# Attention and routed feed-forward on one core: the projection is rounded first in a unit, packed rows are 4 KB, and the bias of the values is added at the end

### What does this kernel compute?

```python
xn = layernorm(x)                     # x: 16 x 256 x 256, f32, no affine part
q, k, v = xn @ Wq + bq, xn @ Wk + bk, xn @ Wv + bv     # 16 heads of 16
att = softmax(q k^T / sqrt(16))       # per batch and head, 256 x 256
s = att @ v + xn
logits = xn @ router_w.T              # 8 experts, top 1, score = sigmoid of it
xr = xn * score                       # sent to the one expert of its token
routed = (up * silu(gate)) @ down_proj[e],  [gate | up] = xr @ gate_up_proj[e]
shared = (silu(xn @ shared_gate_w) * (xn @ shared_up_w)) @ shared_down_w
out = x + s * silu(shared + routed)
```

### What was edited?

In a unit, `hi_parts` and `lo_parts` come first on ScalarE and VectorE, then the maxima (`max_hi`, `max_lo`, and `max_t` first on TensorE), and SyncE issues `store_qk` ahead of `max_rows`. `stag` has two buffers. The columns of a unit are ordered so that each row of a pack transfer is 4 KB long in place of two pieces of 2 KB; the order of heads in `weighted` and `norm` follows. xn is no longer read into `xa` for each batch: three batches are read into it at once ahead of the units, and the scatter takes the others from `xst`, which TensorE's transposes read anyway. `add_xn` is gone; the projection of the values is copied by ScalarE without its bias, and in the last stage GpSimd forms `sx` = s + xn + bias from the rows of xn that are there as `x2`. Declarations, semaphores and the same moves in the opening of each engine's program are left out below.

```diff
@@ -146,8 +147,8 @@
         KP = [sb(f"KP{w}", [P, UW], F32R) for w in range(RING)]
-        stag = sb("stag", [P, 2, 2, N], F32R)
-        xa = sb("xa", [P, 2, 2, D])
+        stag = sb("stag", [P, 2, 2, 2, N], F32R)
+        xa = sb("xa", [P, 3, 2, D])
         xT = sb("xT", [P, 2, 2, KD, N], F32R)
...
@@ -347,7 +349,7 @@
                 sp.dma_start(qk_d[bass.ds(count(i, w), 1), :, :, :, :].rearrange("u a l p t -> p (u a l) t"),
-                             stag[:, :, :, :].rearrange("p a l t -> p (a l) t").bitcast(F32)).then_inc(qk_out[s], 16)
+                             stag[:, w % 2, :, :, :].rearrange("p a l t -> p (a l) t").bitcast(F32)).then_inc(qk_out[s], 16)
...
@@ -359,11 +361,11 @@
                 def part(a, l0, l1, half):
-                    return qk_d[bass.ds(u, 1), a, l0:l1, :, :].rearrange("u l (d g b e) t -> (u l d) g b (e t)",
-                                                                        g=2, b=2, e=2)[:, :, half, :]
+                    return qk_d[bass.ds(u, 1), a, l0:l1, :, :].rearrange("u l (d b h) t -> (u l d) b (h t)",
+                                                                        b=2, h=UH // 2)[:, half, :]
                 def place(t, half, r0, r1):
-                    return t[s][HALF * half + r0:HALF * half + r1, :].rearrange("p (g c) -> p g c", g=2).bitcast(F32)
+                    return t[s][HALF * half + r0:HALF * half + r1, :].bitcast(F32)
                 for half in range(2):
...
@@ -404,25 +405,26 @@
                 sp.wait_ge(xn_out[hf], 16 * (TT // GT))
+            sp.dma_start(xa[:, :, :, :].rearrange("p b j c -> p (b j) c"),
+                         xn_d[0:3 * N, :].rearrange("(t p) c -> p t c", p=P)).then_inc(xa_in, 16)
             def step(i, w):
                 m, b = w % 2, i * 2 + w // 2
                 first = isinstance(i, int) and RING * i + w == 0
                 if exists(i, w, 3):
                     pack(i, w + 3)
+                if not first and exists(i, w, AHEAD - 1):
+                    store_qk(i, w + AHEAD - 1)
                 if exists(i, w, 1):
                     max_rows(i, w + 1)
-                if not first and exists(i, w, AHEAD - 1):
-                    store_qk(i, w + AHEAD - 1)
                 if m == 0 and exists(i, w, 6):
                     sp.wait_ge(xt_ready, b + 2)
+                    if not (isinstance(i, int) and i == 0):
+                        sp.wait_ge(xr_ready, b * 4 + 8)
                     rows(b + 3, (w // 2 + 1) % 2, xst, xst_in)
-                if m == 0:
-                    wait(sp, s_added, count(i, w, 1, 0))
-                    if not first:
-                        store_s(b - 1)
-                    if exists(i, w, 2):
-                        rows(b + 1, (w // 2 + 1) % 2, xa, xa_in)
+                if m == 0 and not first:
+                    sp.wait_ge(normed, count(i, w, 1, 0))
+                    store_s(b - 1)
...
@@ -475,15 +477,16 @@
                 b, (h1, p1) = q_of(h, p), before_turn(h, p)
-                if after:
-
-                    sp.wait_ge(x2_ready, b + 1)
-                    load_pair(b + 2, p)
                 if now:
                     wait(sp, o_done, b - 1)
                     sp.dma_start(sl[:, p, :, :], pair_rows(s_d, b)).then_inc(fin_in[p], 16)
                     sp.dma_start(xl[:, p, :, :], pair_rows(x, b)).then_inc(fin_in[p], 16)
+                if after:
+
+                    sp.wait_ge(x2_ready, b + 1)
+                    sp.wait_ge(s_added, b + 1)
+                    load_pair(b + 2, p)
                 if last:
...
@@ -559,34 +562,40 @@
-            def scatter(i, w):
-
-                b, par = i * 2 + w // 2, (w // 2) % 2
-                pool.wait_ge(xa_in[par], i * 16 + 16)
+            def scatter(b, nth, src):
+
                 for j in range(2):
-                    wait(pool, scattered[j], b * 16)
+                    wait(pool, scattered[j], nth * 16)
                     g.tensor_copy(idx2[:, j:j + 1], dest[:, bass.ds(b * 2 + j, 1)]).then_inc(xr_ready, 1)
-                    g.tensor_tensor(xr[:, j, :], xa[:, par, j, :],
+                    g.tensor_tensor(xr[:, j, :], src[:, j, :],
                                     score[:, bass.ds(b * 2 + j, 1)].to_broadcast([P, D]), ALU.mult).then_inc(xr_ready, 1)
-                pool.wait_ge(xr_ready, b * 4 + 4)
+                pool.wait_ge(xr_ready, nth * 4 + 4)
                 pool.sem_inc(batches_sent, 1)
                 for j in range(2):
                     g.indirect_dma_start(out=xs_d, out_offset=bass.IndirectOffsetOnAxis(ap=idx2[:, j:j + 1], axis=0),
                                          in_=xr[:, j, :], in_offset=None).then_inc(scattered[j], 16)
-            def add_xn(i, w):
-
-                m, par = w % 2, (w // 2) % 2
-                pool.wait_ge(normed, count(i, w, 1, 1))
-                cols = slice(P * m, P * m + P)
-                g.tensor_tensor(sst[:, :, cols], sst[:, :, cols], xa[:, par, :, cols], ALU.add).then_inc(s_added, 1)
+            def scatter_early(b, nth):
+
+                pool.wait_ge(xa_in, 16)
+                scatter(b, nth, xa[:, b, :, :])
+
+            def scatter_loaded(i, w, nth):
+
+                par = (w // 2 + 1) % 2
+                pool.wait_ge(xst_in[par], i * 16 + (2 + w // 2) * 16)
+                scatter(i * 2 + (w // 2 + 3), nth, xst[:, par, :, :])
             def body(i):
+                opening = isinstance(i, int) and i == 0
                 for w in range(RING):
-                    if w % 2 == 0:
-                        scatter(i, w)
-                    if not (isinstance(i, int) and i == 0 and w == 0):
-                        add_xn(i, w - 1)
+                    if opening and w == 0:
+                        scatter_early(0, 0)
+                    if opening and w == 2:
+                        scatter_early(1, 2)
+                        scatter_early(2, 3)
+                    if w % 2 == 1 and exists(i, w, AHEAD):
+                        scatter_loaded(i, w, (1 if w == 1 else 4) if opening else i * 2 + (w // 2 + 3))
                     loads = not isinstance(i, int) or i < 2 * WRING
...
@@ -633,10 +641,18 @@
                          .then_inc(r_in[p], 16)
+                if now:
+                    pool.wait_ge(fin_in[p], h * 32 + 32)
+                    pool.wait_ge(x2_in[p], h * 16 + 16)
+                    g.tensor_tensor(sx[:, p, :, :], sl[:, p, :, :], x2[:, p, :, :], ALU.add).then_inc(s_added, 1)
+                    pool.wait_ge(s_added, b + 1)
+                    g.tensor_tensor(sx[:, p, :, :], sx[:, p, :, :],
+                                    bvb[:, :].rearrange("p (o c) -> p o c", o=1).to_broadcast([P, 2, D]), ALU.add)\
+                     .then_inc(bias_added, 1)
                 if last:
                     pool.wait_ge(z_silu, b)
-                    pool.wait_ge(fin_in[p1], h1 * 32 + 32)
-                    g.tensor_tensor(o1[:, p1, :, :], gz[:, p1, :, :], sl[:, p1, :, :], ALU.mult).then_inc(gated, 1)
+                    pool.wait_ge(bias_added, b)
+                    g.tensor_tensor(o1[:, p1, :, :], gz[:, p1, :, :], sx[:, p1, :, :], ALU.mult).then_inc(gated, 1)
                     pool.wait_ge(gated, b)
...
@@ -678,11 +694,11 @@
                 act.wait_ge(qk_ready, count(i, w, 1, 1))
-                if not (isinstance(i, int) and RING * i + w == 0):
-                    s, use = slot_use(i, w - 1) if w % RING else (RING - 1, i + w // RING)
+                if not (isinstance(i, int) and RING * i + w < 2):
+                    s, use = slot_use(i, w - 2)
                     act.wait_ge(qk_out[s], use * 16)
                 for a in range(2):
-                    ins = a_.activation(stag[:, a, 0, :], ps[:, PROJ, a * N:(a + 1) * N], ACT.Identity,
+                    ins = a_.activation(stag[:, w % 2, a, 0, :], ps[:, PROJ, a * N:(a + 1) * N], ACT.Identity,
                                         bias=bqk[:, a, w % 2:w % 2 + 1])
...
@@ -694,6 +710,12 @@
+
+            def v_copy(n_done, par, j):
+
+                act.wait_ge(v_ready, n_done)
+                a_.activation(V[:, par, j, :, 0:DH], ps[:, PROJ, 0:D].rearrange("p (h d) -> p h d", d=DH), ACT.Copy)\
+                  .then_inc(v_copied, 1)
...
@@ -731,16 +756,18 @@
                 first = isinstance(i, int) and RING * i + w == 0
+                if not first and exists(i, w, AHEAD - 1):
+                    hi_parts(i, w + AHEAD - 1)
+                if exists(i, w, 1):
+                    max_hi(i, w + 1)
                 exps(i, w, 0)
                 exps(i, w, 1)
-                if exists(i, w, 1):
-                    max_hi(i, w + 1)
-                if not first and exists(i, w, AHEAD - 1):
-                    hi_parts(i, w + AHEAD - 1)
                 exps(i, w, 2)
                 if not first:
                     o_copy(i, w - 1, 1)
                 exps(i, w, 3)
+                if exists(i, w, 2):
+                    v_copy(count(i, w, 1, 3), (w // 2 + 1) % 2, w % 2)
```

(55 more changed lines are left out.)

### Where does the old version spend its time?

How to read it: one execution, slowest core, us unless ns; L and a number is a source line. 1 busy time by engine, 2 the same in 40 slices (tenths; PEclk the granted TensorE clock), 3 DMA queues, 4 the chain that set the end, 5 groups by cost and what they waited for, 6 DMA issues and landing times.

```text
span 813.2 us, 17988 instructions
## 1 busy us (share of the span) xinstructions
PE 688.9 (85%) x5438; PEld 555.0 (68%) x5439; DVE 436.4 (54%) x933; ACT 328.7 (40%) x693; POOL 295.2 (36%) x346
## 2 busy tenths in 40 slices
PE   1776797778778778778877899999999999999995
PEld 1545565456455555546644588888888899999994
DVE  6648776566566656666654144444444444444442
ACT  1331265445445445545545432223323233343332
POOL 6000234423343232434222106474670024555555
PEclk9977599798988888998888599999999999999998
DMA  9452464756547475554542143333311133544542
GB/s 292 160 190 92 137 172 144 191 163 187 170 144 186 151 208 156 184 164 147 177 151 74 37 158 129 129 129 135 131 56 52 45 124 90 168 130 129 152 151 85
DMA packets 95043, 115.31 MB, mean 142 GB/s; under 512 B 11201, under 2 KB 76865, under 8 KB 95009
## 3 DMA queue, kind: packets, MB, share of 16 engines
q1 hardware_dynamic: 88016, 92.98, 37.8%
q0 software_dynamic: 6992, 21.90, 8.2%
HBM read 74.72 MB, written 39.58 MB: 141 GB/s over the span
## 4 chain that ended last, share of the span: by engine, by line
PE 51%; SPq 25%; DMA 10%; issue 5%; DVE 5%; ACT 2%; POOL 1%; POOLq 0%; DVEq 0%; ACTq 0%
PE ps L1397 20%; PE ps L1424 10%; SPq L380 8%; DMA qk_d<-stag 7%; PE ps L1144 7%; PE ps L1488 4%; SPq L370 4%; SPq L369 4%; SPq L368 4%; SPq L371 4%; PE ps L1262 3%; PE ps L1238 3%; DMA QP<-mm 2%; PE ps L1191 1%; DVE mx L974 1%
## 5 line engine op out<-in xcount | busy, mean ns | idle before, releaser
L974 DVE TENSOR_REDUCE mx<-ps 128x2 f32<-128x512 f32 x256 | 165.0, 683 | 90.7 <-PE ps L1214 90.5
L1238 PE MATMUL ps<-QP,KP 50*128 50x256 f32 x512 | 109.8, 343 | 57.0 <-DMA QP<-mm 42.8
L1238 PEld LDWEIGHTS ps<-QP,KP 50*128 50x128 f32 x512 | 80.0, 218 | 94.7 <-issue 62.5
L724 ACT ACTIVATE late<-ps 128x512 f32<-128x512 f32 x128 | 73.3, 598 | 111.4 <-PE ps L1238 111.3
L1214 PE MATMUL ps<-KP,QP 48*128 48x256 f32 x512 | 108.3, 342 | 3.3 <-DVE mx L974 3.3
L1397 PE MATMUL ps<-WHI,xTf 128*128 x312 | 101.6, 407 | 0.6 <-ACT xTf L762 0.6
L582 POOL TENSOR_TENSOR sst<-sst,xa 128x256 f32<-128x256 f32 x32 | 23.5, 734 | 202.5 <-DVE sst L993 202.4
L1424 PE MATMUL ps<-xT,SHI 128*128 128x256 f32 x512 | 87.8, 283 | 0.9 <-ACT xT L783 0.8
L1214 PEld LDWEIGHTS ps<-KP,QP 48*128 48x128 f32 x512 | 79.2, 217 | 4.9 <-DVE mx L974 4.0
L724 ACT ACTIVATE PT<-ps 128x512 f32<-128x512 f32 x128 | 69.7, 595 | 20.0 <-PE ps L1238 18.8
L1424 PEld LDWEIGHTS ps<-xT,SHI 128*128 128x128 f32 x512 | 72.9, 192 | 1.3 <-issue 1.0
(11 more groups left out here) (163 smaller groups left out, 1332.0 us busy)
## 6 DMA issues: line engine op xcount, KB each, us to landing
qk_d<-stag SPq DMA_DIRECT2D x32, 512.0 KB, 3.0
QP<-qk_d SPq DMA_DIRECT2D x64, 128.0 KB, 3.1
KP<-qk_d SPq DMA_DIRECT2D x64, 128.0 KB, 2.9
WRAW<-in_wgu POOLq DMA_DIRECT2D x16, 512.0 KB, 5.1
xin<-xs_d SPq DMA_DIRECT2D x39, 128.0 KB, 2.0
ys_d<-yb SPq DMA_DIRECT2D x39, 128.0 KB, 1.7
x_all<-in_x SPq DMA_DIRECT2D x4, 1024.0 KB, 9.3
xn_d<-xnr SPq DMA_DIRECT2D x8, 512.0 KB, 3.1
```

Source lines behind the costliest of these rows:

```text
L724: a_.activation(PT[gr][:, kt, hp * 512:hp * 512 + 512], ps[:, ST + c % 2, :], ACT.Exp, scale=DH ** -0.5).then_inc(exp_done, 1)
L974: v.reduce_max(mx[:, w % 2, at_h:at_h + 2, j], SA[c % 3], AX.X).then_inc(s_reduced, 1)
L1238: return mmul(ps[:, ST + c % 2, h * N:(h + 1) * N], KP[s][rows, col + kt * P:col + (kt + 1) * P], QP[s][rows, col:col + N], start=True, st ...
```

### What were the times without the change?

| what | before |
|---|---|
| time, median of 3 runs | 809.2 us (804.12 to 809.86) |
| the profiled execution | 814.98 us, its span 813.2 us |
| PE busy | 688.9 us (85%) |
| PEld busy | 555.0 us (68%) |
| DVE busy | 436.4 us (54%) |
| ACT busy | 328.7 us (40%) |
| POOL busy | 295.2 us (36%) |
| chain that ended last | PE 51%, SPq 25%, DMA 10%, issue 5%, DVE 5% |
| hardware DMA queue q1 | 88016 packets, 92.98 MB |

### What happened to the run time?

Run time went down by 4.0%.

The changed kernel takes 776.99 us (median of 4 runs, 771.25 to 781.98) against 809.53 us before: ratio 0.9598, 95% interval 0.949 to 0.9705. The profiled execution has a span of 779.9 us, before 813.2.

| stretch, us | before | after | difference |
|---|---|---|---|
| up to the first transposed scores | 86.4 | 82.1 | -4.3 |
| attention units, first to last transposed scores | 372.8 | 321.3 | -51.5 |
| from there to the first shared product (the experts) | 197.3 | 196.9 | -0.4 |
| last stage, first to last shared product | 142.1 | 164.0 | +21.9 |
| behind it | 14.6 | 15.6 | +1.0 |

A forecast was written before the change was run, and what follows sets the result against it. The prediction took SyncE's queue, waiting for the rounding store's landing, to bound the attention units. From 809 us it took 62 for the units and added 4 for the last stage: 751 us, 731 to 775 in 8 of 10 cases.

The forecast's parts named there:

- forecast +4 us: Last stage: two more GpSimd operations per pair make GpSimd the bound, 0.3 us over each of 16 pairs.
- 6.4 + 2.9 = 9.3 us per pair: Last stage, GpSimd: present work of 6.4 us plus 2.9 us for two added operations, against a period of 8.99 us.
- forecast -62 us: Attention units: storing ahead of the max rows hides the store's landing, cutting the period from 12.04 to 9.9 us.
- TensorE's 9.6 us: Attention units: TensorE's busy time per unit, just under the new period, so shorter pack issues from 4 KB rows count nothing.
- the period of 9.9 us per unit: Attention units, SyncE's queue: 5.7 + 0.6 + 2.8 + 0.3 = 9.4 us, plus about 1.0 us every second unit.
- some 29 units: Attention units: the count by which the saving per unit, 12.04 - 9.9 us, was multiplied to give 62 us.
- The way to the other side: Attention units: max rows queued behind a 512 KB store land late, period stays 12 us, about 814 us; slower given 0.02.

### Why was the prediction wrong?

The kernel was forecast at 751 us (731 to 775) and takes 777. The direction was right; the sum missed in two terms, above all in the last.

**The last stage (forecast +4 us, measured +21.9): the main miss.** I took the two new GpSimd operations as work only: 6.4 + 2.9 = 9.3 us per pair beside TensorE's 9.0. The work was sized rightly: with the loads and additions placed earlier, all of it fits into 9.16 us per pair, and the stage takes 142.7 us against 142.1 before, with TensorE busy 141.6 of 142 us as before the change (141.5). What I left out is that the additions stand behind one transfer and ahead of another. s and x of a pair are loaded only after the output of the pair before, which did no harm while s was needed last; now the first addition starts from s and stands in GpSimd's program ahead of the gate product of the pair before, so each turn runs through output, issue, landing (3 us), two additions, gate product, last addition: 10.6 us. And the load of xn for TensorE now waits for GpSimd's read of that buffer: TensorE waited 14.2 us for it in 11 waits, and was busy 147.1 of 164 us. Moving the load of s alone took the stage from 164.0 to 156.7 us; moving the additions ahead of the gather as well, from 156.7 to 142.7 (the second move was not run without the first). With the additions left out it was 142.1. So 21.3 of the 21.9 us that were given back go with the two waits and hardly any with the operations. Both waits can be read from the diff: one addition waits for `fin_in`, one load for `s_added`. The Trainium skill, "DMA: Bandwidth & Descriptors", in its rules for kernel authors, says to issue a DMA early and wait on its semaphore late so that the setup overlaps; the traces agree: both loads issued earlier, at the same work, are worth 21.3 us of the stage.

**The units (forecast -62 us, measured -51.5, and -4.3 ahead of them): nearly the right size, by luck.** That SyncE's queue bound the units was right: its share of the chain that ended last fell from 25% to 9%, and with the order of the store and the length of the rows both undone the unit stage took 372.5 us, as before the change (372.8). But I gave all 62 us to the order (the store issued ahead of the max rows, to hide its landing), and counted nothing for the rows of 4 KB, because TensorE's 9.6 us would then set the period. With the order alone the period was 11.1 us, so TensorE had not taken over. Measured against 372.5 with both undone: the order alone 343.7 (-28.8, less than half of the forecast), the 4 KB rows alone 327.9 (-44.6), both 321.3 (-51.2; 315.3, 312.2 and 315.2 in three kernels with the same units). One term too large and one put at nothing nearly made up for each other. Each alone gets over half of the gain, since both relieve the same queue; with both in, TensorE is busy 234.9 of 260 us (100 to 360 us of the span; before 207.1), so little is left to gain from the queue. The rows cut the eight pack issues from 5.61 to 3.70 us per unit. The Trainium skill, "Perfetto Trace Analysis", under what DMA-bound means, counts a solid sequencer track as one way to be DMA-bound, and large descriptors as what helps there; the rows of 4 KB agree, as their shorter issues alone took the stage from 372.5 to 327.9 us.

**The step that failed there** is the period of 9.9 us per unit for the order alone: it is a sum of issue times and leaves out the times when the queue stands. With the order changed and the rows still in pieces of 2 KB it measured 11.1 us, in four units as over the whole stage, with gaps such as 3.3 us between the max rows and the next pack; between 100 and 400 us the queue waited 16.3 us for landings of the store. (The forecast also counted some 29 units; the stage as cut here has 31 steps, which would have made it 66 us, further off.) The changed kernel has such gaps too: its period is 10.4 us over the stage, with units of 8.5 to 9.3 us and, in between, some of 10 to 12.4. Its queue still waits for the landing of the store, 25.3 us in 11 waits (before 35.2 in 24), and newly 23.6 us for the attention output that it is to store.

**What the gaps go with.** In the chain that ended last, between 130 and 310 us of the span, five landings took 5.0 to 8.4 us, of the store (from 135.89 and 258.22) or of the max rows (from 178.22, 219.08 and 300.90). GpSimd had issued 768 KB of expert weights 4.5 to 7.7 us ahead of each of the five, at 131.38, 253.68, 171.56, 211.92 and 293.20 us, and at no other time in that stretch. The kernel before issues the same loads, and no landing in its chain there took more than 3.8 us. That the loads cause the late landings was not tried.

**The 4.3 us ahead of the units** were not forecast and were not tested; the six variants, both undone included, all reach the first transposed scores at 83.0 to 84.4 us (before 86.4), so at least part of it comes from the rest of the change.

**The way to the other side** that I named (max rows landing late behind the store, the period staying at 12 us) did not come about: the period fell to 10.4 us, although single max rows did land 5 to 6 us after their issue.

**The main cause of the measured outcome**: the units lost 51.5 us, because the pack issues on SyncE's queue got 1.9 us shorter per unit and the queue no longer stands in nearly every unit, up to 3.2 us, for the landing of the store, whose issue now goes ahead of 2.7 us of other issues; with these two things undone, all 51 us were gone (372.5 us). The last stage gave 21.9 us back, because its new additions stand between transfers. The kernel with that mended takes 756.7 us, ratio 0.9308 to the kernel before.

### What carries over to other kernels?

An operation moved into a stage costs more than its duration when it stands between two transfers: ask for each new wait what issued the data, and for each buffer that it reads which load now waits for it. Place it by its inputs; here a new place for one load and two additions was worth 20 us at the same work. When one queue is the bound, price everything on it, the number and shape of its issues as well as its waits: two cures of the same queue do not add up, and only the kernel with both undone shows what they are worth. Undone one at a time they cost 22.4 and 6.6 us here, undone together 51.2.

### What did the runs show that I had not expected?

- The issue of one pack read on SyncE's queue (128 or 64 KB) mostly takes 0.56 to 0.69 us with two pieces of 2 KB per partition and 0.32 to 0.42 us with one of 4 KB, while a store of 512 KB takes 0.40 us, and four issues of the max rows (4 KB each) 2.72 us. The bytes do not set the issue time.
- Max rows can land late: the fourth issue of a unit began by 300.90 us, its data landed 5.02 us later, and TensorE started on them at 306.14; the granted clock of the window 300 to 312 us was 0.75. This is the last of the five late landings told above. The chain of that stretch:

```profile
300.23 0.63 SPq L382
300.86 0.04 issue
300.90 5.02 DMA QP<-mm
305.92 0.22 issue
306.14 0.57 PE ps L1253
```

- Kernels with the same units had unit stages of 312.2 to 321.3 us, one execution each. The profiled execution of the changed kernel (321.3) was the longest of its four (781.98 us, median 776.99), that of the 312.2 us the shortest of its four (749.59 us, median 753.53). Where the 9 us come from was not found; differences of that size between two unit stages prove little by themselves.
